# Dividing the first loads of the attention stage over several blocks of the stage before it

### Which function is being tuned?

```python
x = L0_attn_x                                  # (8, 1024, 256) float32
xn = _layernorm(x)
# attention: 16 heads of 16
qkv = xn @ w_qkv                               # split in q, k, v per head
scores = q @ k.T / sqrt(256)                   # causal
out = softmax(scores) @ v                      # then @ w_o
# experts: router relu(xn @ rw1 + rb1) @ rw2 + rb2, top 2 of 8,
# rows dispatched into 8 x 1024 slots,
# relu(disp @ ew1 + eb1) @ ew2 + eb2, weighted and added back
return x + attention + ffn
```

### Which lines change?

Before, at the end of block 3, one run of 24 loads for `ks` and `qs` of groups 0 and 1, and then the loads of `w1` and the values of unit 0, are issued. After, block 3 issues `ks` of group 0, block 4 `qs` of group 0, block 6 `w1` and the values, block 7 `ks` of group 1, and block 8 `qs` of group 1. The waits for the stores stay at block 3. Nothing else differs.

```diff
                         sp.wait_ge(q_stored[k], 16 + 16 * 2)
                     sp.wait_ge(v_stored, 16 + 64 * 2)
                     sp.wait_ge(k_ones, 1)
-                    for g in range(2):
-                        load_stack(ks[g], 1, TERMS_K, 0, g, qk_ready[g])
-                        load_stack(qs[g], 0, TERMS_Q, 0, g, qk_ready[g])
+                if n in (3, 7):
+                    load_stack(ks[n // 4], 1, TERMS_K, 0, n // 4, qk_ready[n // 4])
+                if n in (4, 8):
+                    load_stack(qs[n // 8], 0, TERMS_Q, 0, n // 8, qk_ready[n // 8])
+                if n == 6:
                     sp.wait_ge(rw1_lo, 1)
                     load_w1(0)
                     load_v(0, 0, 0)
```

### Where does the old version spend its time?

One profiled execution on the slowest core, in us unless ns is written; L12 is line 12 of the kernel. 1 busy time (PEld: TensorE's weight loads), 2 busy tenths in 40 slices (PEclk: granted clock), 3 DMA queues, 4 the chain that ended last, 5 costly groups with the idle time before them and its releaser, 6 DMA issues.

```text
span 1792.9 us, 35718 instructions
## 1 busy us (share of the span) xinstructions
PE 1718.9 (96%) x12077; PEld 1097.6 (61%) x12077; DVE 1382.1 (77%) x4052; ACT 1158.1 (65%) x2425; POOL 824.3 (46%) x822
## 2 busy tenths in 40 slices
PE   6995999998899999999999999999999999999998
PEld 5774777775456566556655655565565556555655
DVE  6664787776678788888888888888888888888882
ACT  4552544444766777677677667776777777677666
POOL 5552555554533543453354334443543443444334
PEclk9997999998999999999999999999999999999999
DMA  9666655444344545454544545453556444454412
GB/s 326 220 165 192 191 172 157 153 150 126 81 89 74 101 81 106 70 104 87 89 93 75 102 72 91 84 103 72 101 81 110 73 100 96 78 93 75 79 37 51
DMA packets 159255, 197.29 MB, mean 110 GB/s; under 512 B 26699, under 2 KB 134227, under 8 KB 158944
## 3 DMA queue, kind: packets, MB, share of 16 engines
q1 hardware_dynamic: 135392, 173.68, 42.1%
q0 software_dynamic: 23680, 21.33, 7.8%
HBM read 113.32 MB, written 93.91 MB: 116 GB/s over the span
## 4 chain that ended last, share of the span: by engine, by line
PE 83%; DVE 6%; ACT 3%; issue 3%; DMA 3%; SPq 2%; POOL 1%; DVEq 0%; ACTq 0%; POOLq 0%
PE bank L1330 20%; PE bank L1466 15%; PE bank L1487 15%; PE bank L1364 13%; PE bank L1334 5%; PE bank L1335 5%; PE bank L1336 5%; DVE bank L1166 2%; DMA xb<-in_L_attn_x_dram 1%; PE bank L1430 1%; SPq L493 1%; DMA xd<-disp 1%; ACT pt L923 1%; PE bank L1451 1%; PE bank L1343 1%
## 5 line engine op out<-in xcount | busy, mean ns | idle before, releaser
L923 ACT ACTIVATE pt<-bank 128x512 f32<-128x512 f32 (+3 forms) x1536 | 747.1, 494 | 391.5 <-PE bank L1466 365.6
L1166 DVE CUSTOM_DVE_ANT_0 bank<-bank,causal 128x128 f32<-128x128 f32 (+3 forms) x1024 | 502.9, 498 | 190.6 <-PE bank L1364 175.0
L1466 PE MATMUL bank<-qs,ks 98*128 98x512 bf16 (+3 forms) x1536 | 519.2, 338 | 11.6 <-ACT pt L923 7.1
L1364 PE MATMUL bank<-ks,qs 96*128 96x512 bf16 (+3 forms) x1536 | 502.6, 330 | 14.7 <-DVE mxB L1169 6.4
L1169 DVE TENSOR_REDUCE mxB<-bank 128x1 f32<-128x512 f32 x512 | 347.9, 688 | 46.4 <-PE bank L1364 39.1
L1466 PEld LDWEIGHTS bank<-qs,ks 98*128 98x128 bf16 x1536 | 148.5, 97 | 307.7 <-ACT pt L923 215.5
L745 POOL TENSOR_SCALAR_AFFINE_SELECT pt<-pt 128x512 f32<-128x512 f32 x256 | 169.0, 660 | 359.3 <-ACT pt L923 358.3
L1487 PE MATMUL bank<-pt,vh 128*32 128x512 f32 (+3 forms) x3072 | 329.7, 501 | 0.6 <-POOL pt L745 0.6
L767 POOL TENSOR_TENSOR hl<-hf,hh 128x512 fp32r<-128x512 f32 x128 | 164.0, 1281 | 128.7 <-ACT hh L965 128.7
L1364 PEld LDWEIGHTS bank<-ks,qs 96*128 96x128 bf16 x1536 | 149.9, 99 | 51.7 <-DVE mxA L1166 13.4
L1330 PE MATMUL bank<-w2h,hl 128*128 128x256 f32 x512 | 178.1, 348 | 0.0
(11 more groups left out here) (172 smaller groups left out, 3164.7 us busy)
## 6 DMA issues: line engine op xcount, KB each, us to landing
qk_parts<-qst SPq DMA_DIRECT2D x64, 384.0 KB, 2.6
ks<-qk_parts SPq DMA_DIRECT2D x192, 128.0 KB, 4.4
qs<-qk_parts SPq DMA_DIRECT2D x192, 128.0 KB, 7.1
v_ones<-vst SPq DMA_DIRECT2D x64, 256.0 KB
wstage<-in_L_ffn_ew_dram SPq DMA_DIRECT2D x16, 1024.0 KB, 7.7
vh<-v_ones SPq DMA_DIRECT2D x32, 512.0 KB, 3.7
disp<-fill SPq DMA_DIRECT2D x8, 1088.0 KB, 11.8
xd<-disp SPq DMA_DIRECT2D x32, 272.0 KB, 8.3
```

Of the source, the lines that this page charges most:

```text
L923: nc.scalar.activation(pt[s % 2][:, j, 0:nq], bS2[j % 2][:, 0:nq], ACT.Exp, scale=RS).then_inc(exp_done, 1)
L1166: nc.vector.tensor_tensor_reduce(bank, bank, causal[:, 512 - nk:512], 1.0, LOWEST, ALU.add, ALU.max, accum_out=dst).then_inc(s1_max, 1)
L1364: o = mm(bank[:, 0:nk], qs[g][0:KR, qt // 4, j, P * (qt % 4):P * (qt % 4 + 1)], ks[g][0:KR, kc, j, 0:nk], start=True, stop=True)
L1466: o = mm(bank[:, 0:nq], ks[g][0:KR + MROWS, kt // 4, j, P * (kt % 4):P * (kt % 4 + 1)], qs[g][0:KR + MROWS, c, j, q0 - 512 * c:512], start ...
```

### How fast was the old version?

| what | value |
|---|---|
| time, median of 3 runs | 1790.37 us (1789.29 to 1792.35) |
| profiled execution: its own time, its span | 1794.62 us, 1792.9 us |
| TensorE busy, share of the span | 1718.9 us, 96% |
| VectorE, ScalarE, GpSimd busy | 77%, 65%, 46% |
| mean granted clock of TensorE | 0.987 |
| loads of `ks`, of `qs` (`L493`) | 128 KB each, six to a stack |
| load of `w1` (`wstage`), of values (`vh`), of x (`xb`) | 1024 KB, 512 KB, 512 KB |

### What happened to the run time?

Run time went down by 1.1%.

| | before | after |
|---|---|---|
| time, median | 1790.75 us (4 runs, 1789.29 to 1792.35) | 1770.78 us (4 runs, 1769.47 to 1776.36) |
| ratio of the means, 95% interval | | 0.9894 (0.9872 to 0.9917) |
| profiled execution: its own time, its span | 1794.62, 1792.9 us | 1770.6, 1768.9 us |
| TensorE busy | 1718.9 us | 1712.3 us |
| mean granted clock | 0.987 | 0.996 |

The kernel became faster by 20.0 us (1790.75 less 1770.78), 1.1%.

The account below looks back on a forecast made before the run. The prediction took TensorE to bound phase 1, outside one late block. 1790.4 less 23.1 us lost, plus 3 us for five smaller delays of x, gives 1770 us, range 1765 to 1778.

Parts of the forecast that it names:

- 23.1 us are lost on the path that sets the end: Phase 1, the two intervals ending in blocks 4 and 5: they sum to 72.0 us against 48.9, so 23.1 lost.
- a landing near 9 us after the end of the block before is about the limit: Phase 1, loads of x: landing later than about 9 us delays the block; one interval was 0.4 us too long.
- The step that gave each piece its price: Delays of x: 0.3 us at each of blocks 3, 4, 7, 8, about 2 us at block 6, together some 3 us.

### Why was the prediction right, and where its terms were off?

In this part a mark is the start of the eight router matmuls that come once per block of phase 1, an interval is the time from one mark to the next, the burst is the unbroken run of loads at the end of block 3 before the change, and a piece is what each of blocks 3, 4, 6, 7 and 8 issues of it after the change.

**The main cause.** In the kernel before, the load of x for block 6 stood in SyncE's queue behind 24 loads of `ks` and `qs` and the loads of `w1` and values. It was issued 12.9 us after the burst began and took 18.87 us to land, where the median load of x takes 4.3. VectorE's program takes the statistics of these rows before it copies the router's logit parts out of PSUM. The trace has VectorE waiting 23.8 us for the rows and TensorE 22.2 us for that copy, in block 4; TensorE's next eight router matmuls then took 1.88 us instead of 0.79, at a granted clock that had fallen to 0.50 (145.6 to 152.2 us), the lower level of 1.2 GHz. Issuing this one load ahead of the whole burst removed the wait of block 4, and the kernel took 1775.86 us against 1791.84 before. That is the shown cause of most of the gain: 16.0 us with this one load moved. The Trainium skill, "DMA: Bandwidth & Descriptors", section "Queues, rings and completion order", says that each DMA engine consumes the descriptors of a ring in order. The trace agrees: the last of the 24 loads landed at about 147.0 us and x at 152.18.

**The step "23.1 us are lost on the path that sets the end".** Right, and somewhat too small. It took 24.4 us, the interval that ends in block 7, as the normal one for blocks 4 and 5 too; from block 6 on an interval already carries score tiles. In the divided kernel with each load of x moved ahead of its piece (1769.44 us) the two intervals were 23.56 and 23.55 us, so the loss was 72.0 less 47.1, 24.9 us.

**The step "a landing near 9 us after the end of the block before is about the limit".** About right, on a thin base. It read the limit from one interval of 24.8 us, 0.4 more than the next. TensorE did wait 0.6 us for VectorE in that block, but two intervals of the same kernel in which VectorE did not wait for x at all were 24.95 and 24.21 us, so 0.4 us is within what the blocks differ by anyway. After the change the pieces of blocks 6, 7 and 8 begin right after the last store, at 191.45, 215.89 and 241.62 us; x landed 8.5, 9.2 and 10.8 us later, and the blocks after them paid 0, 0.8 and 1.9 us. Behind the piece of block 4, in a block without score tiles, 10.1 us (142.88 to 152.95) cost 0.3.

**The step that gave each piece its price.** The sum came out (3 us forecast, 3.0 measured as the difference between pieces ahead of x and pieces behind it), but by luck, as a term that was too large and two that were too small cancelled:

- `w1` and values at block 6 were put at 2 us, from the mean pace of the backlog. They cost nothing that shows: x landed 7.2 us after its issue, 8.5 us after the piece began, and the interval that ends in block 7 was 24.44 us, as before the change. The backlog's mean hid two paces. With only `w1` and values moved out of the burst, a third of its bytes, the kernel gained just 2.95 us (1788.89 us), and x still took 16.58 us: most of the delay is the stacks'.
- `ks` and `qs` of group 1 at blocks 7 and 8 were put at 0.3 us each and cost 0.8 and 1.9 (25.72 and 26.22 us against 24.94 and 24.36 with x ahead). In these blocks TensorE also computes score tiles whose maxima VectorE takes right behind the statistics of x. In the two intervals TensorE waited 0.7 and 1.7 us for such maxima, and not at all in the same two of before. The six issues of block 8 also took 4.67 us instead of 2.8.
- The pieces of blocks 3 and 4 were put at 0.3 us each and cost about 0 and 0.3.

**What the prediction did not see.** The burst also held back the stores issued behind it. With the load of x for block 6 moved ahead of the burst, the four stores of v behind it still took 12.63 us to issue, the next load of x came late, and TensorE lost 5.2 us in block 5 and some of its clock after it. In the kernel before, where these stores took 12.80 us, this lay hidden under the longer wait. Dividing the burst takes both away, which is why it ended lower (1770.78 us) than with that one load moved ahead (1775.86 us).

**The net.** In the two profiled executions 24.9 less 3.0 us accounts for the 22.0 us between the marks of blocks 3 and 15. The medians moved by 20.0 us, with 15 to 23 us inside the interval of the ratio, and by 21.1 us against the later 13 runs of the kernel before (1791.84 us). The forecast gain was 20: that it met the median to within 1 us is partly luck, since its loss was 1.8 us too small.

### What carries over to other kernels?

Here a queue that issues in program order made an urgent load of 512 KB as late as everything ahead of it: when prefetches for a later stage share a queue with the loads that feed the present one, put the urgent load first, and divide the prefetch so that what follows, stores included, is not held either. Find the slack of the urgent load from several blocks that show a slightly late landing (here about 9 us), not from one interval, and price each piece by the landing times of its own kind of transfer, not by the mean pace of a mixed backlog. And look past the first wait: what stands behind the same backlog shows up one block later once the first wait is gone.

### What did the runs show of the hardware that was not expected?

- Equal bytes were far from equal time. Before, the 24 loads onto 16 partitions each (128 KB) landed at about 118 GB/s over 26.6 us; 2 MB of `w1`, values and x landed in the next 5.2 us. Other transfers ran too: all together moved 167 GB/s from 120.4 to 133.3 us, 183 GB/s from 133.3 to 145.6, and 465 GB/s from 145.6 to 152.2. That some of the bytes of `w1`, values and x moved before the last stack landed is possible, and why the stacks are slower (the few partitions, for one) was not tried.
- Behind the long backlog not only landings came late but issues too. The four stores of v took 12.80 us to issue behind the burst, 12.63 us with x moved ahead of it, and 15.44 us with the four stacks alone at block 3; in the block before they took 2.7. What holds an issue back there was not tried. After the change the `qs` piece at block 8 took 4.67 us for six issues, and 4.76 us with x ahead of it, where the other pieces of six took 2.8 to 3.0; what made that one slower stays open.
